# Down products of two weight tiles summed in one PSUM bank, in the feed-forward part of a two-layer kernel

## The chip, the cores and the metric

One core of one Trainium2 chip runs the whole program in one launch. The time is microseconds of the device, from the first to the last instruction and what lies around them; lower is better. Three runs of the kernel before gave 1873.21, 1873.23 and 1874.83 us, a median of 1873.23 us.

## The reference

Two layers on x, 1024 tokens of 512 numbers, in fp32. The change lies in the last part, the gated feed-forward of layer 1 (`lora(x, w, a, b)` is `x @ w.T + (x @ a.T) @ b.T`, of rank 16):

```python
x = x + L0_attention(norm(x)) + L0_ffn(norm(x))
xn = layernorm(x)
gate = lora(xn, gate_w, gate_a, gate_b)      # 512 -> 1376
up = lora(xn, up_w, up_a, up_b)              # 512 -> 1376
hidden = silu(gate) * up
x = x + L1_attention(xn) + lora(hidden, down_w, down_a, down_b)   # 1376 -> 512
```

## The kernel before, in words

`build` runs `layer0`, `layer1` (attention) and `gated` (the feed-forward part) one after the other; only `gated` is touched. Each engine has its own instruction list, written out by hand, and semaphores order them; no planner is at work. The residual stays in SBUF as `resid`, eight token tiles of 128 by 512. The normed input stands transposed in `xth` and `xtl`. Every fp32 product is made of three: a value is split in a high part of type fp32r and a low part, the rest, and `products` (lines 66 to 71) issues high x high, high x low and low x high into one PSUM range. All matmuls of the part come from lines 69, 70 and 71, apart from the folds and transposes.

The 1376 hidden rows are FT = 11 weight tiles of 128 rows (the last has 96). For each tile j the steps are:

- Loads. SP fetches gate, up and down weights of tile j to `raw`, 256 KB each, slot `3 * (j % 2) + which`. Each load waits for `w_split`, that is, for the low part of the same piece of tile j - 2.
- Folds. TensorE multiplies the low-rank factors (L1682 for gate and up, four small matmuls each; L1686 for down, one matmul of 512 columns), into bank 6 or 7 by turns. A fold waits until the fold two before it has been added. VectorE adds the bank to `raw` (L1824, `fold_added`).
- Splits. ScalarE copies `raw` to `wh` (L1765, `high`), GpSimd subtracts to `wl` (L1875, `low`). Both buffers have six slots, two tiles of three pieces.
- Gate and up. For each half b of the tokens TensorE issues 12 products for gate and 12 for up, into banks 2b and 2b + 1: 48 matmuls in all.
- Hidden. ScalarE makes silu from the gate bank (L1771), VectorE multiplies the up bank by it to `hid` (L1832), ScalarE copies to `hidh` (L1779), GpSimd subtracts to `hidl` (L1882). `hidh` and `hidl` hold two tiles.
- Down. For each of the eight token tiles t, three products (128 x 512 output) go into bank 4 + t % 2, and VectorE adds the bank to `resid[:, t, :]` (L1858). The products of t wait for the addition of t - 2; those of t = 0 for all eight additions of the tile before.

The order of TensorE in the loop over j is: gate and up of j + 1, folds 0 and 1 of tile j + 2 (gate, up), down of j, fold 2 of tile j + 2 (down). VectorE has the same order: hid of j + 1, fold additions 0 and 1, eight residual additions, fold addition 2. ScalarE has silu and hidh of j + 1, then `high` of the three pieces of j + 2; GpSimd hidl of j + 1, then `low` of the three. After the last tile SP writes each row tile of `resid` out when its last addition is done.

Of the kernel before, what the change touches and what calls it, by code (L numbers as in the profile page):

```python
# [15 lines left out]
ALU = mybir.AluOpType  # L16
# [7 lines left out]
P = 128  # L24
# [1550 lines left out]
        sp.dma_start(raw[0:n, k, :], src).then_inc(arrived, 16)  # L1575


def gated(nc, a, keep):
    ctx = ExitStack()
    with ctx:  # L1580
        def sb(name, shape, dt=F32):
            return ctx.enter_context(nc.sbuf_tensor(name, shape, dt))
# [4 lines left out]
        resid, xth, xtl = keep["resid"], keep["xth"], keep["xtl"]  # L1587
        ps = ctx.enter_context(nc.psum_tensor("ps2", [P, 8, 512], F32))
        raw, low0 = keep["raw"], keep["rot"]
        wh, wl = sb("wh2", [P, 6, BLK], F32R), sb("wl2", [P, 6, BLK], F32R)  # L1590
        sg, hid = sb("sg", [P, NB, BLK]), sb("hid", [P, NB, BLK])
        hidh, hidl = sb("hidh", [P, 2, S], F32R), sb("hidl", [P, 2, S], F32R)

        araw, identf = keep["araw"], keep["identf"]
        REST, FP = FH - BEGIN, FT * P
# [21 lines left out]
        def rows(j):  # L1617
            return FLAST if j == FT - 1 else P
# [2 lines left out]
            return (arep[:, c0:c1, :].rearrange("p c (k r) -> p c k r", r=RANK),  # L1621
                    araw[:, c0:c1, :].unsqueeze(2).to_broadcast([P, c1 - c0, RROWS // RANK, RANK]))

        def tile(buf, j, which):

            k = 3 * (j % 2) + which
            return buf[:, k, 0:DT * rows(j)] if which < 2 else buf[0:rows(j), k, :]

        def fold_bank(j, which):

# [5 lines left out]
        @block.sync  # L1636
        def _(sp):
            sp.wait_ge(l_zero, 1)
            for r in range(3):
                sp.dma_start(lraw[RS * r:RS * r + RANK, DB_COLS], a["down_b"]).then_inc(l_in[0], 16)  # L1640
            for r in range(3):
                band = slice(RS * r, RS * r + RANK)
                for which, name in enumerate(("gate", "up")):
                    sp.dma_start(lraw[band, which * REST:(which + 1) * REST], a[name + "_b"][:, BEGIN:FH]).then_inc(l_in[1], 16)
            for j in range(2, FT):
                for which in range(3):
                    sp.wait_ge(w_split, 3 * j + (which - 5))
                    load_chunk(sp, a, raw, j, j % 2, which, rows(j), raw_in[3 * (j % 2) + which])
            for t in range(ST):
                sp.wait_ge(added, ST * (FT - 1) + t + 2)  # L1650
                sp.dma_start(a["out"].rearrange("(t p) d -> p t d", p=P)[:, t, :], resid[:, t, :]).then_inc(out_done, 16)
            sp.wait_ge(out_done, 16 * ST)

        @block.tensor
        def _(pe):
            pe.sem_inc(down_filled, 1)

            def turn_a(i):
                bank, c0, c1 = A_TILES[i]
                pe.wait_ge(*((gu_spread, 1) if i < 2 else (down_spread, 1)))  # L1660
# [28 lines left out]
            def gate_up(j, between=()):  # L1689
                n, par = rows(j), j % 2  # L1690
                for b in range(NB):
                    if between:
                        between[b]()
                    if j:
                        pe.wait_ge(hid_made, j * 2 + (b - 1))
                    for which in range(2):
                        if b == 0:
                            pe.wait_ge(w_split, 3 * j + which + 1)
                        k = 3 * par + which
                        w3h = wh[:, k, 0:DT * n].rearrange("p (d n) -> p d n", d=DT)  # L1700
                        w3l = wl[:, k, 0:DT * n].rearrange("p (d n) -> p d n", d=DT)
                        out = ps[0:n, 2 * b + which, :]
                        for d in range(DT):
                            last = products(pe, out, (w3h[:, d, :], w3l[:, d, :]),
                                            (xth[:, d, b * BLK:(b + 1) * BLK], xtl[:, d, b * BLK:(b + 1) * BLK]), d == 0, d == DT - 1)
                    last.then_inc(gu_filled, 1)

            def down(j):
                n, par = rows(j), j % 2
                if j == 0:  # L1710
                    pe.wait_ge(a_low, len(A_TILES))
                pe.wait_ge(hid_low, 2 * j + 2)
                pe.wait_ge(w_split, 3 * j + 3)
                for t in range(ST):
                    if not (j == 0 and t < 2):
                        pe.wait_ge(added, ST * j + max(1, t))
                    products(pe, ps[:, 4 + t % 2, :], (hidh[0:n, par, t * P:(t + 1) * P], hidl[0:n, par, t * P:(t + 1) * P]),
                             (wh[0:n, 3 * par + 2, :], wl[0:n, 3 * par + 2, :]), True, True).then_inc(down_filled, 1)

            def more_turns():  # L1720
                turn_a(2)
# [10 lines left out]
                fold(j, which)  # L1732
            turn_a(4)
            fold(1, 2)
            for j in range(FT):
                if j + 1 < FT:
                    gate_up(j + 1)
                if j + 2 < FT:
                    fold(j + 2, 0)
                    fold(j + 2, 1)  # L1740
                down(j)
                if j + 2 < FT:
                    fold(j + 2, 2)

        @block.scalar
        def _(act):
# [10 lines left out]
            def high(j, which):  # L1757
                f = 3 * j + which
                act.wait_ge(fold_added, f + 1)
                if j >= 2:  # L1760
                    if which < 2:
                        act.wait_ge(gu_filled, 2 * j - 2)
                    else:
                        act.wait_ge(down_filled, ST * j - (ST - 1))
                nc.scalar.activation(tile(wh, j, which), tile(raw, j, which), ACT.Copy).then_inc(w_high, 1)  # L1765

            def silu(j):
                n = rows(j)
# [2 lines left out]
                    nc.scalar.activation(sg[0:n, b, :], ps[0:n, 2 * b, :], ACT.Silu).then_inc(silu_done, 1)  # L1771

            def hidden(j):
                n, par = rows(j), j % 2
                for b in range(NB):
                    act.wait_ge(hid_made, 2 * j + (b + 1))
                    if j >= 2:
                        act.wait_ge(down_filled, ST * j - (ST - 1))
                    nc.scalar.activation(hidh[0:n, par, b * BLK:(b + 1) * BLK], hid[0:n, b, :], ACT.Copy).then_inc(hid_high, 1)  # L1779

            high(0, 0)
            high(0, 1)
# [7 lines left out]
            hidden(0)  # L1790
            high_a(4)
            high(1, 2)
            for j in range(FT):
                if j + 1 < FT:
                    silu(j + 1)
                    hidden(j + 1)
                if j + 2 < FT:
                    for which in range(3):
                        high(j + 2, which)

        @block.vector
        def _(dve):
            dve.sem_inc(added, 1)
            nc.vector.memset(lraw[:], 0.0).then_inc(l_zero, 1)  # L1804
            band = slice(2 * RS, RROWS)
            nc.vector.tensor_copy(stb[:], low0[0:RROWS, 0:2 * BEGIN]).then_inc(b_high, 1)
# [12 lines left out]
            def add(j, which):  # L1819
                f = 3 * j + which  # L1820
                dve.wait_ge(fold_filled, f + 1)
                if j >= 2:
                    dve.wait_ge(raw_in[3 * (j % 2) + which], 16 * (j // 2))
                nc.vector.tensor_tensor(tile(raw, j, which), fold_bank(j, which), tile(raw, j, which), ALU.add).then_inc(fold_added, 1)  # L1824

            def hidden(j):
                n = rows(j)
# [18 lines left out]
            add(1, 2)  # L1846
            dve.wait_ge(gu_high, 1)
            nc.vector.tensor_tensor(stc[band, GU_COLS], lraw[band, GU_COLS], stc[band, GU_COLS].bitcast(F32), ALU.subtract).then_inc(gu_low, 1)
            for j in range(FT):
                if j + 1 < FT:  # L1850
                    hidden(j + 1)
                if j + 2 < FT:
                    add(j + 2, 0)
                    add(j + 2, 1)
                dve.wait_ge(added, ST * j + 1)
                for t in range(ST):
                    dve.wait_ge(down_filled, ST * j + (t + 2))
                    nc.vector.tensor_tensor(resid[:, t, :], ps[:, 4 + t % 2, :], resid[:, t, :], ALU.add).then_inc(added, 1)  # L1858
                if j + 2 < FT:
                    add(j + 2, 2)  # L1860

        @block.gpsimd
        def _(pool):
# [3 lines left out]
            def low(j, which):  # L1867
                f = 3 * j + which
                pool.wait_ge(w_high, f + 1)
                if j >= 2:  # L1870
                    if which < 2:
                        pool.wait_ge(gu_filled, 2 * j - 2)
                    else:
                        pool.wait_ge(down_filled, ST * j - (ST - 1))
                nc.gpsimd.tensor_tensor(tile(wl, j, which), tile(raw, j, which), tile(wh, j, which).bitcast(F32), ALU.subtract).then_inc(w_split, 1)  # L1875

            def hidden(j):
                n, par = rows(j), j % 2
                for b in range(NB):
                    pool.wait_ge(hid_high, 2 * j + (b + 1))  # L1880
                    cols = slice(b * BLK, (b + 1) * BLK)
                    nc.gpsimd.tensor_tensor(hidl[0:n, par, cols], hid[0:n, b, :], hidh[0:n, par, cols].bitcast(F32), ALU.subtract).then_inc(hid_low, 1)  # L1882

            for j, which in ((0, 0), (0, 1), (0, 2), (1, 0), (1, 1)):
                low(j, which)
            hidden(0)
            low(1, 2)
            for j in range(FT):
                if j + 1 < FT:
                    hidden(j + 1)  # L1890
                if j + 2 < FT:
                    for which in range(3):
                        low(j + 2, which)


# [84 lines left out]
```

## Time and profile before

| | |
|---|---|
| span of the profiled execution | 1872.5 us |
| its own time | 1874.25 us |
| mean granted clock of TensorE | 0.974 of full speed |
| TensorE matmul busy | 1738.1 us (93%) |
| VectorE busy | 1219.5 us (65%) |
| ScalarE busy | 734.8 us (39%) |
| GpSimd busy | 696.2 us (37%) |
| feed-forward part | about 1636 to 1872.5 us |

PE is TensorE, PEld its weight load (beside the matmuls), DVE VectorE, ACT ScalarE, POOL GpSimd, SPq the queue of SyncE. Matmuls are pipelined, so the records of neighbours overlap: what counts is the distance from start to start. Text in brackets behind a record is the idle time of the engine before it and what ended it.

### The profile page before, as it was taken

How to read it: one execution, taken by the hardware profiler on the slowest of the kernel's cores; microseconds unless marked ns; L12 is line 12 of the kernel's file. 1: busy time of each engine (PE TensorE's matmuls, PEld its weight loads, DVE VectorE, ACT ScalarE, POOL GpSimd, SP SyncE). 2: the span in 40 equal slices, each digit the busy share in tenths (PEclk: the TensorE clock that was granted, in tenths of full speed). 3: DMA queues.
4: the chain of work that ended last, by engine and by line, in shares of the span. 5: the costliest groups of instructions: out<-in, count | busy, mean ns of one | idle time of the engine just before them, and what ended most of it. 6: DMA issues, size and time to landing. Idle time of an engine off the chain costs nothing. (4 is left out here: it accounts for less than half of the span.)

```text
span 1872.5 us, 34346 instructions
## 1 busy us (share of the span) xinstructions
PE 1738.1 (93%) x11175; PEld 1288.9 (69%) x11175; DVE 1219.5 (65%) x2274; ACT 734.8 (39%) x1546; POOL 696.2 (37%) x806
## 2 busy tenths in 40 slices
PE   4988999999978999999999999999999999989998
PEld 3643343333756887887887878878878878767776
DVE  7778888854476666676676676676676576554444
ACT  4424455567014514514515515415425425432211
POOL 3002422115055355354354255255265254132332
PEclk9988999999989999999999999999999999989999
DMA  5000000000020000000001001001001001021101
GB/s 136 1 1 2 2 2 2 2 2 12 1 71 24 18 18 24 18 17 29 13 17 30 12 18 35 7 18 35 6 18 41 1 18 52 1 56 41 34 30 45
DMA packets 30797, 42.45 MB, mean 23 GB/s; under 512 B 11493, under 2 KB 12741, under 8 KB 30645
## 3 DMA queue, kind: packets, MB, share of 16 engines
q1 hardware_dynamic: 30666, 40.55, 7.6%
q8 instruction: 101, 1.65, 0.3%
q14 instruction: 30, 0.25, 0.0%
HBM read 38.25 MB, written 2.10 MB: 22 GB/s over the span
## 5 line engine op out<-in xcount | busy, mean ns | idle before, releaser
L1460 DVE TENSOR_TENSOR ptnl<-ps,ptnh 128x512 fp32r<-128x512 f32 (+1 forms) x320 | 203.8, 637 | 135.7 <-ACT ptnh L1378 130.0
L1378 ACT ACTIVATE ptnh<-ps 128x512 fp32r<-128x512 f32 (+1 forms) x320 | 177.6, 555 | 268.2 <-PE ps L1304 265.0
L69 PE MATMUL ps<-xth,wh 128*128 128x512 f32 (+1 forms) x560 | 224.9, 402 | 5.7 <-POOL wl L1875 4.1
L670 ACT ACTIVATE pt<-ps 128x512 f32<-128x512 f32 x288 | 171.8, 597 | 134.1 <-PE ps L485 83.9
L71 PE MATMUL ps<-xth,wl 128*128 128x512 f32 (+1 forms) x560 | 222.3, 397 | 0.0
L70 PE MATMUL ps<-xtl,wh 128*128 128x512 f32 (+1 forms) x560 | 222.1, 397 | 0.0
L978 POOL TENSOR_TENSOR wl<-wl,onehot 128x256 f32 (+1 forms) x128 | 94.0, 734 | 324.7 <-DVE onehot L802 315.1
L818 DVE TENSOR_REDUCE negm<-ps 128x128 f32 (+14 forms) x256 | 184.1, 753 | 43.4 <-PE ps L463 39.7
L1448 DVE TENSOR_REDUCE negm<-ps 128x1 f32<-128x768 f32 (+3 forms) x224 | 183.5, 819 | 37.4 <-PE ps L1282 34.8
L69 PE MATMUL ps<-ptnh,vh 128*128 128x256 f32 x576 | 183.7, 319 | 10.2 <-DVE ptnl L1460 9.7
L71 PE MATMUL ps<-ptnh,vl 128*128 128x256 f32 x576 | 161.3, 280 | 0.0
L70 PE MATMUL ps<-ptnl,vh 128*128 128x256 f32 x576 | 160.7, 279 | 0.0
L69 PE MATMUL ps<-kth,qth 128*128 128x512 f32 (+2 forms) x352 | 141.5, 402 | 5.0 <-DVE rot L1434 2.7
L1405 ACT ACTIVATE plong<-ps,negm 128x1024 f32<-128x1024 f32 (+3 forms) x128 | 121.9, 952 | 47.6 <-DVE negm L1448 46.5
L1550 POOL TENSOR_SCALAR pshort<-pshort,rinv 128x128 f32<-128x128 f32 (+3 forms) x64 | 34.1, 533 | 279.0 <-DVE rinv L1485 279.0
L1304 PE MATMUL ps<-identf,plong 128*128 128x128 f32 x832 | 128.6, 274 | 4.2 <-DVE resid L1478 2.1
L497 PE MATMUL ps<-pt,vaug 128*32 128x128 f32 x2304 | 125.2, 290 | 3.1 <-ACT acc_sb L683 2.5
L1550 POOL TENSOR_SCALAR plong<-plong,rinv 128x1024 f32<-128x1024 f32 (+3 forms) x64 | 61.5, 961 | 178.4 <-DVE rinv L1485 178.4
L71 PE MATMUL ps<-kth,qtl 128*128 128x512 f32 (+2 forms) x352 | 127.1, 361 | 0.0
L70 PE MATMUL ps<-ktl,qth 128*128 128x512 f32 (+2 forms) x352 | 127.1, 361 | 0.0
L69 PEld LDWEIGHTS ps<-xth,wh 128*128 128x128 f32 (+1 forms) x560 | 106.1, 189 | 29.2 <-DVE hid L1832 2.4
L69 PEld LDWEIGHTS ps<-ptnh,vh 128*128 128x128 f32 x576 | 109.7, 190 | 22.5 <-DVE ptnl L1460 16.9
(212 smaller groups left out, 3926.5 us busy)
## 6 DMA issues: line engine op xcount, KB each, us to landing
raw<-in_w SPq DMA_DIRECT2D x48, 256.0 KB, 2.6
raw<-in_wo SPq DMA_DIRECT2D x32, 256.0 KB, 2.5
raw<-in_gate_main SPq DMA_DIRECT2D x10, 256.0 KB, 2.6
raw<-in_up_main SPq DMA_DIRECT2D x10, 256.0 KB, 2.8
raw<-in_down_main SPq DMA_DIRECT2D x10, 256.0 KB, 2.6
resid<-in_x SPq DMA_DIRECT2D x4, 512.0 KB, 5.2
out<-resid SPq DMA_DIRECT2D x8, 256.0 KB, 2.0
wl<-in_wq SPq DMA_DIRECT2D x1, 1024.0 KB, 7.9
```

The costliest lines, as they stand in the source:

```text
L69: pe.matmul(out, lh, rh, start=first, stop=False)
L70: pe.matmul(out, lh, rl, start=False, stop=False)
L71: return pe.matmul(out, ll, rh, start=False, stop=last)
L497: last = pe.matmul(ps[32 * j:32 * j + 32, ACCB, 0:P], vaug[:, kt, :], pt[:, place(t, kt, odd), j * P:(j + 1) * P], start=kt == 0, stop=kt ...
L670: nc.scalar.activation(pt[:, at, :], ps[:, TB[at], :], ACT.Exp).then_inc(exp_done, 1)
L818: nc.vector.tensor_reduce(negm[:, t % 2, bass.ds(h, 1)], ps[:, m_bank(t, j):m_bank(t, j) + 4 // m_slots(t), :].rearrange("p b c -> p (b c) ...
L1304: last = nc.tensor.transpose(ps[:, b, (2 * (kk - k) + i) * P:(2 * (kk - k) + i + 1) * P], pbuf(2 * j + i)[:, kk * P:(kk + 1) * P], identf[:])
L1378: nc.scalar.activation(ptnh[:, i % PT_RING, 0:w], ps[:, b, 0:w], ACT.Copy).then_inc(high_ready, 1)
L1405: nc.scalar.activation(pbuf(n), src, ACT.Exp, bias=negm[:, n:n + 1], accum_out=rowsum[:, n:n + 1]).then_inc(exp_ready, 1)
L1448: nc.vector.tensor_reduce(negm[:, i:i + 1], qk_banks(i)[:, 0:(t + 1) * P], AX.X, ALU.max, negate=True).then_inc(max_ready, 1)
L1460: nc.vector.tensor_tensor(ptnl[:, i % PT_RING, 0:w], ps[:, b, 0:w], ptnh[:, i % PT_RING, 0:w].bitcast(F32), ALU.subtract).then_inc(low_rea ...
L1550: nc.gpsimd.tensor_scalar(pbuf(n - 1), pbuf(n - 1), rinv[:, n - 1:n], 1.0, ALU.mult, ALU.mult)
```

## The change

Down products go in groups of weight tiles, `DOWN`. `BEFORE[i]` lists the tiles whose gate and up precede group i. For each token tile the products of all tiles of a group accumulate in one bank (the first of them starts it, the last stops it), and one addition follows. Four weight tiles of down weights (`wdh`, `wdl`, new) and of `hidh`, `hidl` are kept; `wh` and `wl` shrink to four slots. The three folds of a tile now stand together behind gate and up, on every engine, and so do their additions and splits. The products of t = 0 no longer wait for the last addition before. The extra count of one on `added` and `down_filled` goes.

```diff
+DOWN = ((0,), (1, 2), (3, 4), (5, 6), (7, 8), (9, 10))
+BEFORE = ((1,), (2, 3), (4, 5), (6, 7), (8, 9, 10), ())
+HSLOTS = 4
...
-        wh, wl = sb("wh2", [P, 6, BLK], F32R), sb("wl2", [P, 6, BLK], F32R)
+        wh, wl = sb("wh2", [P, 4, BLK], F32R), sb("wl2", [P, 4, BLK], F32R)
+        wdh, wdl = sb("wdh", [P, HSLOTS, BLK], F32R), sb("wdl", [P, HSLOTS, BLK], F32R)
-        hidh, hidl = sb("hidh", [P, 2, S], F32R), sb("hidl", [P, 2, S], F32R)
+        hidh, hidl = sb("hidh", [P, HSLOTS, S], F32R), sb("hidl", [P, HSLOTS, S], F32R)
...
+        def folded_after(j):
+            return 2 if j == 1 else j + 2
+        def slot_free(eng, j):
+            if j >= HSLOTS:
+                eng.wait_ge(down_filled, ST * next(i + 1 for i, group in enumerate(DOWN) if j - HSLOTS in group))
+        def part_free(eng, j, which):
+            if which == 2:
+                slot_free(eng, j)
+            elif j >= 2:
+                eng.wait_ge(gu_filled, 2 * j - 2)
...
-            def down(j):
+            def down(i, members):
...
-                pe.wait_ge(hid_low, 2 * j + 2)
-                pe.wait_ge(w_split, 3 * j + 3)
+                pe.wait_ge(hid_low, 2 * members[-1] + 2)
+                pe.wait_ge(w_split, 3 * members[-1] + 3)
                 for t in range(ST):
-                    if not (j == 0 and t < 2):
-                        pe.wait_ge(added, ST * j + max(1, t))
-                    products(pe, ps[:, 4 + t % 2, :], (hidh[0:n, par, t * P:(t + 1) * P], hidl[0:n, par, t * P:(t + 1) * P]),
-                             (wh[0:n, 3 * par + 2, :], wl[0:n, 3 * par + 2, :]), True, True).then_inc(down_filled, 1)
+                    if not (i == 0 and t < 2):
+                        pe.wait_ge(added, ST * i + t - 1)
+                    for j in members:
+                        n, slot = rows(j), j % HSLOTS
+                        last = products(pe, ps[:, 4 + t % 2, :], (hidh[0:n, slot, t * P:(t + 1) * P], hidl[0:n, slot, t * P:(t + 1) * P]),
+                                        (wdh[0:n, slot, :], wdl[0:n, slot, :]), j == members[0], j == members[-1])
+                    last.then_inc(down_filled, 1)
+            def fold_tile(j):
+                if j < FT:
+                    for which in range(3):
+                        fold(j, which)
...
-            for j in range(FT):
-                if j + 1 < FT:
-                    gate_up(j + 1)
-                if j + 2 < FT:
-                    fold(j + 2, 0)
-                    fold(j + 2, 1)
-                down(j)
-                if j + 2 < FT:
-                    fold(j + 2, 2)
+            for i, members in enumerate(DOWN):
+                for j in BEFORE[i]:
+                    gate_up(j)
+                    fold_tile(folded_after(j))
+                down(i, members)
+                if i == 0:
+                    fold_tile(3)
... (ScalarE, VectorE and GpSimd: the same loop over DOWN and BEFORE)
+            for i in range(len(DOWN)):
+                for j in BEFORE[i]:
+                    hidden(j)
+                    add_tile(folded_after(j))
+                if i:
+                    dve.wait_ge(added, ST * i)
                 for t in range(ST):
-                    dve.wait_ge(down_filled, ST * j + (t + 2))
+                    dve.wait_ge(down_filled, ST * i + t + 1)
                     nc.vector.tensor_tensor(resid[:, t, :], ps[:, 4 + t % 2, :], resid[:, t, :], ALU.add).then_inc(added, 1)
+                if i == 0:
+                    add_tile(3)
```

## Rows read from the trace of the kernel before

**Rows 1.** The page: busy time by engine, and the output transfers.

```profile
PE 1738.1 (93%) x11175; PEld 1288.9 (69%) x11175; DVE 1219.5 (65%) x2274; ACT 734.8 (39%) x1546; POOL 696.2 (37%) x806
...
out<-resid SPq DMA_DIRECT2D x8, 256.0 KB, 2.0
```

**Rows 2.** Groups, 1636.4 to 1872.5 us: busy us, mean ns | idle before, releaser.

```profile
L1858 DVE TENSOR_TENSOR resid<-ps,resid 128x512 f32<-128x512 f32 x88 | 59.7, 688 | 14.3 <-PE ps L71 14.1
...
L69 PE MATMUL ps<-wh,hidh 128*128 128x512 f32 (+1 forms) x88 | 38.8, 441 | 11.6 <-DVE resid L1858 9.7
```

**Rows 3.** Waits, 1636.4 to 1872.5 us: who <- for whom: us in total, times, longest.

```profile
PEld ps L69 <- DVE resid L1858: 28.7, 55, 1.4
```

**Rows 4.** Timeline, 1715 to 1743 us: start, us, engine, line, what.

```profile
1716.21 1.00 PE L1682 MATMUL ps<-stc,sta 96*128 96x128 f32 x8
1716.41 0.60 ACT L1771 ACTIVATE sg<-ps 128x512 f32<-128x512 f32 x1 [4.98 <-PE ps L71]
...
1717.04 0.69 DVE L1832 TENSOR_TENSOR hid<-ps,sg 128x512 f32<-128x512 f32 x1 [4.88 <-ACT sg L1771]
1717.06 0.45 PE L69 MATMUL ps<-wh,hidh 128*128 128x512 f32 x1
...
1717.65 1.28 DVE L1824 TENSOR_TENSOR raw<-ps,raw 128x512 f32<-128x512 f32 x2
...
1718.84 1.28 DVE L1858 TENSOR_TENSOR resid<-ps,resid 128x512 f32<-128x512 f32 x2
...
1719.58 0.50 PE L69 MATMUL ps<-wh,hidh 128*128 128x512 f32 x1 [0.91 <-DVE resid L1858]
...
1721.33 0.50 PE L69 MATMUL ps<-wh,hidh 128*128 128x512 f32 x1
...
1721.66 0.40 PE L70 MATMUL ps<-wl,hidh 128*128 128x512 f32 x1
...
1724.57 0.40 PE L1686 MATMUL ps<-stc,sta 96*128 96x512 f32 x1
...
1725.37 0.68 DVE L1824 TENSOR_TENSOR raw<-ps,raw 128x512 f32<-128x512 f32 x1
...
1735.95 1.01 PE L1682 MATMUL ps<-stc,sta 96*128 96x128 f32 x8
```

**Rows 5.** Timeline of PE: down of tiles 0, 8, 9 and 10, ends.

```profile
1677.55 0.45 PE L69 MATMUL ps<-wh,hidh 128*128 128x512 f32 x1
...
1685.07 0.40 PE L1686 MATMUL ps<-stc,sta 96*128 96x512 f32 x1
...
1835.51 0.46 PE L69 MATMUL ps<-wh,hidh 128*128 128x512 f32 x1
...
1842.77 0.40 PE L1686 MATMUL ps<-stc,sta 96*96 96x512 f32 x1
...
1854.14 0.39 PE L69 MATMUL ps<-wh,hidh 128*128 128x512 f32 x1
...
1862.34 0.47 PE L69 MATMUL ps<-wh,hidh 96*128 96x512 f32 x1 [0.88 <-DVE resid L1858]
...
1868.89 0.39 PE L71 MATMUL ps<-wh,hidl 96*128 96x512 f32 x1
```

**Rows 6.** Timeline of PE: a fold's wait, the opening's longest, and two in attention.

```profile
1532.70 0.39 PE L69 MATMUL ps<-k0h,qth 128*128 128x256 f32 x1 [1.05 <-ACT plong L1405]
...
1534.20 0.58 PE L69 MATMUL ps<-k0h,qth 128*128 128x256 f32 x1 [0.80 <-ACT plong L1405]
...
1660.69 0.66 PE L1682 MATMUL ps<-stb,sta 96*128 96x128 f32 x4 [0.39 <-DVE raw L1824]
...
1664.06 0.77 PE L69 MATMUL ps<-xth,wh 128*128 128x512 f32 x1 [2.13 <-POOL wl L1875]
```

**Rows 7.** Stretches: us, busy us of each engine, PEclk, DMA share, GB/s.

```profile
1534.00:1537.40 3.40, 3.20 (x10) 2.61 (x10) 0.70 (x4) 1.07 (x6) 1.12 (x2) 0.50 0.02 5
...
1716.99:1724.57 7.58, 6.48 (x28) 4.25 (x27) 6.34 (x10) 2.36 (x5) 5.05 (x4) 1.00 0.24 59
```

More of the change, by code:

```diff
@@ L1622, in spread, with raw_tile, part_tile @@
                     araw[:, c0:c1, :].unsqueeze(2).to_broadcast([P, c1 - c0, RROWS // RANK, RANK]))
-        def tile(buf, j, which):
+        def raw_tile(j, which):
             k = 3 * (j % 2) + which
-            return buf[:, k, 0:DT * rows(j)] if which < 2 else buf[0:rows(j), k, :]
+            return raw[:, k, 0:DT * rows(j)] if which < 2 else raw[0:rows(j), k, :]
+        def part_tile(parts, j, which):
+            gate_up_part, down_part = parts
+            if which < 2:
+                return gate_up_part[:, 2 * (j % 2) + which, 0:DT * rows(j)]
+            return down_part[0:rows(j), j % HSLOTS, :]
+        HIGH, LOW = (wh, wdh), (wl, wdl)
+        def folded_after(j):
[8 more added lines that the diff above has]
+                eng.wait_ge(gu_filled, 2 * j - 2)
         def fold_bank(j, which):
@@ L1649, in _ @@
             for t in range(ST):
-                sp.wait_ge(added, ST * (FT - 1) + t + 2)
+                sp.wait_ge(added, ST * (len(DOWN) - 1) + t + 1)
                 sp.dma_start(a["out"].rearrange("(t p) d -> p t d", p=P)[:, t, :], resid[:, t, :]).then_inc(out_done, 16)
@@ L1655, in _ @@
         def _(pe):
-            pe.sem_inc(down_filled, 1)
             def turn_a(i):
@@ L1698, in gate_up @@
                             pe.wait_ge(w_split, 3 * j + which + 1)
-                        k = 3 * par + which
+                        k = 2 * par + which
                         w3h = wh[:, k, 0:DT * n].rearrange("p (d n) -> p d n", d=DT)
@@ L1706, in gate_up @@
                     last.then_inc(gu_filled, 1)
-            def down(j):
-                n, par = rows(j), j % 2
-                if j == 0:
+            def down(i, members):
+                if i == 0:
                     pe.wait_ge(a_low, len(A_TILES))
-                pe.wait_ge(hid_low, 2 * j + 2)
-                pe.wait_ge(w_split, 3 * j + 3)
+                pe.wait_ge(hid_low, 2 * members[-1] + 2)
+                pe.wait_ge(w_split, 3 * members[-1] + 3)
                 for t in range(ST):
-                    if not (j == 0 and t < 2):
-                        pe.wait_ge(added, ST * j + max(1, t))
-                    products(pe, ps[:, 4 + t % 2, :], (hidh[0:n, par, t * P:(t + 1) * P], hidl[0:n, par, t * P:(t + 1) * P]),
-                             (wh[0:n, 3 * par + 2, :], wl[0:n, 3 * par + 2, :]), True, True).then_inc(down_filled, 1)
+                    if not (i == 0 and t < 2):
[9 more added lines that the diff above has]
+                        fold(j, which)
             def more_turns():
@@ L1759, in high @@
                 act.wait_ge(fold_added, f + 1)
[L1760 to L1765, printed above, removed]
+                part_free(act, j, which)
+                nc.scalar.activation(part_tile(HIGH, j, which), raw_tile(j, which), ACT.Copy).then_inc(w_high, 1)
             def silu(j):
@@ L1773, in hidden @@
             def hidden(j):
-                n, par = rows(j), j % 2
+                n = rows(j)
                 for b in range(NB):
                     act.wait_ge(hid_made, 2 * j + (b + 1))
-                    if j >= 2:
-                        act.wait_ge(down_filled, ST * j - (ST - 1))
-                    nc.scalar.activation(hidh[0:n, par, b * BLK:(b + 1) * BLK], hid[0:n, b, :], ACT.Copy).then_inc(hid_high, 1)
+                    slot_free(act, j)
+                    nc.scalar.activation(hidh[0:n, j % HSLOTS, b * BLK:(b + 1) * BLK], hid[0:n, b, :], ACT.Copy).then_inc(hid_high, 1)
             high(0, 0)
@@ L1792, in _, with high_tile @@
             high(1, 2)
[L1793 to L1797, printed above, removed]
-                    for which in range(3):
-                        high(j + 2, which)
+            def high_tile(j):
+                if j < FT:
+                    for which in range(3):
+                        high(j, which)
+            for i in range(len(DOWN)):
+                for j in BEFORE[i]:
+                    silu(j)
+                    hidden(j)
+                    high_tile(folded_after(j))
+                if i == 0:
+                    high_tile(3)
         @block.vector
         def _(dve):
-            dve.sem_inc(added, 1)
             nc.vector.memset(lraw[:], 0.0).then_inc(l_zero, 1)
@@ L1823, in add @@
                     dve.wait_ge(raw_in[3 * (j % 2) + which], 16 * (j // 2))
-                nc.vector.tensor_tensor(tile(raw, j, which), fold_bank(j, which), tile(raw, j, which), ALU.add).then_inc(fold_added, 1)
+                nc.vector.tensor_tensor(raw_tile(j, which), fold_bank(j, which), raw_tile(j, which), ALU.add).then_inc(fold_added, 1)
             def hidden(j):
@@ L1848, in _, with add_tile @@
             nc.vector.tensor_tensor(stc[band, GU_COLS], lraw[band, GU_COLS], stc[band, GU_COLS].bitcast(F32), ALU.subtract).then_inc(gu_low, 1)
[L1849 to L1855, printed above, removed]
+            def add_tile(j):
+                if j < FT:
+                    for which in range(3):
+                        add(j, which)
+            for i in range(len(DOWN)):
+                for j in BEFORE[i]:
+                    hidden(j)
+                    add_tile(folded_after(j))
+                if i:
+                    dve.wait_ge(added, ST * i)
                 for t in range(ST):
-                    dve.wait_ge(down_filled, ST * j + (t + 2))
+                    dve.wait_ge(down_filled, ST * i + t + 1)
                     nc.vector.tensor_tensor(resid[:, t, :], ps[:, 4 + t % 2, :], resid[:, t, :], ALU.add).then_inc(added, 1)
-                if j + 2 < FT:
-                    add(j + 2, 2)
+                if i == 0:
+                    add_tile(3)
         @block.gpsimd
@@ L1869, in low @@
                 pool.wait_ge(w_high, f + 1)
[L1870 to L1875, printed above, removed]
+                part_free(pool, j, which)
+                nc.gpsimd.tensor_tensor(part_tile(LOW, j, which), raw_tile(j, which), part_tile(HIGH, j, which).bitcast(F32), ALU.subtract).then_inc(w_split, 1)
             def hidden(j):
-                n, par = rows(j), j % 2
+                n, slot = rows(j), j % HSLOTS
                 for b in range(NB):
@@ L1881, in hidden @@
                     cols = slice(b * BLK, (b + 1) * BLK)
-                    nc.gpsimd.tensor_tensor(hidl[0:n, par, cols], hid[0:n, b, :], hidh[0:n, par, cols].bitcast(F32), ALU.subtract).then_inc(hid_low, 1)
+                    nc.gpsimd.tensor_tensor(hidl[0:n, slot, cols], hid[0:n, b, :], hidh[0:n, slot, cols].bitcast(F32), ALU.subtract).then_inc(hid_low, 1)
             for j, which in ((0, 0), (0, 1), (0, 2), (1, 0), (1, 1)):
@@ L1887, in _, with low_tile @@
             low(1, 2)
[L1888 to L1891, printed above, removed]
+            def low_tile(j):
+                if j < FT:
                     for which in range(3):
-                        low(j + 2, which)
+                        low(j, which)
+            for i in range(len(DOWN)):
+                for j in BEFORE[i]:
+                    hidden(j)
+                    low_tile(folded_after(j))
+                if i == 0:
+                    low_tile(3)
 def _constants():
```

## The prediction

> **What bounds the kernel now.** First the span and the busy shares: TensorE works 93% of the span of 1872.5 us [rows 1], so the question is where it stands still around the change. The change touches only the feed-forward part, so I read next the groups of instructions of its stretch, 1636 to 1873 us [rows 2]. A product with xth or xtl and one with hidh or hidl have the same size; the reader is to see 88 instructions of each kind of the latter (11 row tiles of the weights times 8 row tiles of the tokens) and 88 VectorE additions of 688 ns, one for every three products. The waits for these additions are 9.7 us at the matmuls [rows 2] and 28.7 us at the weight loads [rows 3]; the two overlap, so this shows who is waited for but not how much time is lost. For that I took the timeline of one row tile [rows 4].
>
> In gate and up TensorE issues a product every 0.232 us: 49 products lie between the third fold product at 1724.57 and the next first fold at 1735.95, 11.38 us [rows 4]. 24 down products at that step are 5.57 us. They take from 1717.06 to 1724.57, 7.51 us. Two causes are in the rows. The first two token tiles' products are issued by 1718.50, and the third waits to 1719.58, since VectorE has two fold additions ahead (1717.65, 1.28 us) and then starts the first residual addition at 1718.84. After that two banks alternate, and a pair of token tiles goes round in 1.75 us (1719.58 to 1721.33) in place of 6 x 0.232 = 1.39: three products, the last one's end, an addition of 0.69 us, and the next products of that bank.
>
> **What the change removes.** Excess over the smooth 5.57 us, tile by tile:
> - Tiles 0 to 7: 7.52 us from 1677.55 to 1685.07 [rows 5], and the same 7.51 in [rows 4]; 8 x 1.95 = 15.6 us.
> - Tile 8: 7.26 us (1835.51 to 1842.77) [rows 5], 1.7 us.
> - Tiles 9 and 10, with no gate and up between them: from 1854.14 to 1868.89 + 0.23, 14.98 us against 11.14, 3.8 us [rows 5]. In it TensorE waits 0.88 us at 1862.34, because tile 10's first products ask for all eight additions of tile 9.
> Together 21.1 us.
>
> With two row tiles in one bank a token tile has six products, 1.39 us. The bank is asked for again one token tile later, 1.39 us after its last product is issued; its last product's end and the addition take 0.16 + 0.04 + 0.69 = about 0.9 us (the last product of [rows 5] is 0.39 long where the step is 0.23; additions from [rows 2]). 0.5 us is left over, so the five groups of two run at the smooth step. That the additions fall from 88 to 48 saves 27.5 us of VectorE, which is not on the path. The number of products stays.
>
> **What it adds.** The third fold product of a tile (down weights) moves from behind the down products to right behind the first two folds. There are only two fold banks, so it waits for the addition of the first fold, and that addition is queued on VectorE behind the second hid product, which waits for silu, which waits for the last up product. Before, nothing waited on this chain, because 24 down products lay between. From [rows 4], with the first fold product issued at 1716.21: silu 1716.41 to 1717.02, hid from 1717.04, fold addition from 1717.65, 0.68 long, to 1718.33, and 0.05 us to wake TensorE. The eight products of the first two folds are issued by 1717.06. So TensorE now stands from 1717.06 to 1718.38, 1.32 us, and restarts with 0.34 in place of 0.23 us (as 1721.33 to 1721.66), 0.11 more: 1.43 us. Behind the waiting product on TensorE's queue stand the next tile's gate and up or a down group; nothing else can go. This happens after gate and up of tiles 1 to 8, for tiles 2 and 4 to 10: 8 x 1.43 = 11.4 us. For tile 3 the fold comes behind down of tile 0: its first addition starts 0.8 us after the last down product is issued (1725.37 against 1724.57 [rows 4]) and ends 0.68 later; the eight products cover 0.85, so 0.7 + 0.1 = 0.8 us.
>
> No row shows this wait in this place. Its nearest rows are the same wait in the opening, 0.39 us at 1660.69, and the longest wait in this part for a chain of several engines, 2.13 us at 1664.06 [rows 6]. With these ends eight of them cost 3 to 17 us (the upper end is 1871 us in the end); I take 1.43, since each link of the chain has its own row in [rows 4].
>
> Down of tile 0 stays alone and keeps the old rhythm, but the fold additions are out of its way: three pairs at 1.75 (the first 1.65) and a last of 1.5 are 6.6 us, 1.1 over the smooth 5.57.
>
> **What costs nothing, and why.** In the groups (1,2) to (7,8) all six inputs of ahead tiles are ready: the last member's hidl is made while the next tile's gate and up run (11.1 us against about 4 us for two hidh and two hidl). In the last group, hidl of tile 10 lies behind the down group (7,8), 11 us. ScalarE and GpSimd now wait in the middle of high and low of tiles 5, 7 and 9 for a down group to free its slot, and silu of the next tile is queued behind that on ScalarE; but this silu needs gate and up's first half, 5.6 us after the group's end, and ScalarE needs 0.6 us. SP's loads wait for w_split only: the down loads of tiles 7 and 9 come some 11 us later than now, and have over 20 us until their fold. If one of these covers were gone, it would show as a wait of the fold addition on a DMA or of the down products on POOL. The end is the same: the last addition ends 0.9 us after the last product is issued, then the output transfer, 2.0 us [rows 1].
>
> **Sum.** 21.1 - 11.4 - 0.8 - 1.1 = 7.8 us. The profiled execution took 1874.25 us (1.75 around its span), so it would be 1866.4; the median of the runs shown is 1873.23, 1.0 lower, and 7.8 us less is 1865.4 us.
>
> **The clock.** In the down stretch with its waits of 1.1 and three of 0.35 us the granted clock stays 1.00; but at 1532.70 and 1534.20, waits of 1.05 and 0.80 us with four short products between them, it fell to 0.50 for 3.4 us; the same happened before 1664.06 after a wait of 2.13 us [rows 6, 7]. At 0.50, the lower of the levels (1.2 instead of 2.4 GHz), a product steps 0.43 us, so a fall costs 1.4 to 1.7 us. The new wait of 1.32 us, behind eight short fold products and ahead of a single one, lies between these cases. The Trainium skill ("TensorE: Matmul & The Clock Gate", "A second HAM failure mode: psum-queue depth-cycling") says that frequent small idle times between groups of products that cycle through PSUM banks can make the clock swing; by it the kernel before should swing in its down products, and the change would win more there. The trace disagrees in that place (1.00) and agrees at 1534. The same page ("Why this matters for your kernels") warns only of idle gaps longer than any here; by that rule no fall comes and the sum stands, though at 1534 the trace has one after shorter gaps.
>
> **Rivals.**
> - The clock falls behind some of the eight new waits. For: the rows at 1532 to 1537. Against: a stretch with 1.95 us of standing per tile never fell in ten tiles. One to four falls at 1.6 us: 1867 to 1872 us.
> - Slower side: it falls behind most of them. From five falls on (5 x 1.6 = 8.0) the gain is gone; with all eight, 12.8 - 7.8 = 5 us slower, 1878 us. Against it is also that at 1532 to 1534 two waits stand close together and here one.
> - The new wait doesn't come, or is as short as in the opening (0.39 + 0.11, 8 x 0.5 = 4 us): 1858 us. Against it: the order of the queues.
> - The groups of two don't run smooth, and each pair of token tiles still loses 0.35 us to the additions: 5 x 4 x 0.35 = 7 us, which leaves 0.8 us of the gain, 1872.4 us. Against it: the 0.5 us left over per token tile.
>
> **How the numbers follow.** Forecast (no fall) 0.66; one to four falls 0.17; five or more 0.08; short wait 0.04; groups not smooth 0.05. Faster or slower is told from 0.2%, 3.7 us, about what a measurement of this kernel resolves: the bounds are 1869.5 and 1877 us. Faster: 0.66 + 0.04 + 0.12 for one or two falls, 0.82. Same: three or four falls 0.05, five to seven 0.04, groups not smooth 0.05, 0.14. Slower: all eight, 0.04. The likeliest alone is 1864 to 1867.5 (the spread of the runs, and 0.2 us per wait). The range takes in three falls upwards and half the way to the short wait downwards: 1861.5 to 1871.
>
> **What would show it.** In the profile after: a wait of TensorE at the third fold (L1686's line) on VectorE's raw addition, eight times 1.2 to 1.4 us; no waits inside groups of two, each 48 products in 11.1 us; VectorE's residual additions 48 with waits for TensorE before nearly each. Wrong would be: no wait at the fold, waits of TensorE for resid in the groups, a clock of 0.50 anywhere from 1680 us on, or waits for POOL or a DMA there.

## The result, and the profile after

The changed kernel takes 1864.7 us (median of 5 runs, 1861.4 to 1867.2), against 1873.23 us; the ratio is 0.9951, with a 95% interval of 0.9937 to 0.9966. The forecast was 1865.4 us.

The span of the profiled execution falls from 1872.5 to 1862.9 us, 9.6 us. Some of that is not the change's: the whole program's runs differ by a few us, and the part before the loop is the same. The clean measure is the stretch that the change rewrites, from the first fold product of tile 2 to the last product of the kernel. Before it goes from 1676.70 to 1868.89, 192.19 us (the end is in [rows 5]; the start is the row `1676.70 1.01 PE L1682` of the same timeline). After, the timeline of TensorE has these ends:

```profile
1676.01 1.01 PE L1711 MATMUL ps<-stc,sta 96*128 96x128 f32 x8
...
1859.34 0.39 PE L71 MATMUL ps<-wdh,hidl 96*128 96x512 f32 x1
```

183.33 us, 8.86 less. The start is 0.69 us earlier than before (noise of what precedes), and the tail is alike: 3.61 us from the last product to the end of the span before, 3.56 after. I use this stretch below, since the spread of the part before it does not touch it. The kernel before has one trace, so its 192.19 us is a single reading; of the changed kernel there is a second one in run 5.

The groups of the feed-forward part, to be held against [rows 2] (line numbers moved: L1858 is now L1895, L1686 is L1715, L1682 is L1711):

```profile
L69 PE MATMUL ps<-wdh,hidh 128*128 128x512 f32 x88 | 34.7, 394 | 0.3
...
L1895 DVE TENSOR_TENSOR resid<-ps,resid 128x512 f32<-128x512 f32 x48 | 33.2, 692 | 27.5 <-PE ps L71 27.3
...
L1715 PE MATMUL ps<-stc,sta 96*128 96x512 f32 (+1 forms) x11 | 5.3, 484 | 9.8 <-DVE raw L1857 9.8
```

The reader is to see that idle time moved from one group to another: the first down products had 11.6 us of it before them and have 0.3; the third fold product had none and has 9.8. VectorE's additions, 48 now, wait for TensorE, 27.3 us instead of 14.1: VectorE is early now where it was late.

The waits of the same stretch, to be held against [rows 3]:

```profile
ACT wdh L1795 <- PE ps L71: 30.9, 3, 10.3
...
PEld ps L1715 <- DVE raw L1857: 11.0, 9, 1.3
PE ps L1715 <- DVE raw L1857: 9.8, 9, 1.2
...
PEld ps L69 <- DVE resid L1895: 2.1, 6, 0.5
```

Nine waits at the third fold are the new term. Three waits of ScalarE of 10.3 us are the slot waits of tiles 5, 7 and 9. They are the longest entry of these and cost nothing: no row has TensorE waiting for ScalarE's chain behind them. The 28.7 us of the weight loads for residual additions are down to 2.1, all in group 0.

Then the timeline of TensorE around group 1, against [rows 4]. Its rows: the first two folds, the third fold with its wait, the first down product, the first gate product after the group, the next folds.

```profile
1711.83 1.00 PE L1711 MATMUL ps<-stc,sta 96*128 96x128 f32 x8
1714.01 0.50 PE L1715 MATMUL ps<-stc,sta 96*128 96x512 f32 x1 [1.17 <-DVE raw L1857]
1714.34 0.39 PE L69 MATMUL ps<-wdh,hidh 128*128 128x512 f32 x1
...
1725.28 0.40 PE L69 MATMUL ps<-xth,wh 128*128 128x512 f32 x1
...
1736.47 1.00 PE L1711 MATMUL ps<-stc,sta 96*128 96x128 f32 x8
```

The fold chain is 2.18 us from the first to the third fold product (forecast 2.17), and 0.33 us pass from the third fold product to the next product (the restart). The group of two tiles takes 10.94 us for 48 products, 0.228 each, with no wait inside; gate and up take 11.19. The chain that ended last shows what stands behind the wait (the rows left out are the second hid product, which starts at 1712.66, and short issue times):

```profile
1712.03 0.61 ACT sg L1801
...
1713.27 0.69 DVE raw L1857
1713.96 0.04 issue
1714.01 0.50 PE ps L1715
```

Last, the clock in the first and the last of five stretches of the loop (columns as in [rows 7]); it is 1.00 in all five:

```profile
1672.00:1700.00 28.00, 25.20 (x116) 19.50 (x114) 11.65 (x18) 7.43 (x13) 10.57 (x9) 1.00 0.20 62
...
1820.00:1859.00 39.00, 39.00 (x171) 30.63 (x170) 13.06 (x19) 4.69 (x8) 5.25 (x5) 1.00 0.10 38
```

Added up by kind, the 8.86 us come out whole (start to start, the last product's step included, from the two timelines of TensorE): the down products take 82.40 us before and 61.32 after, 21.08 less; the folds 9.66 and 21.78, 12.12 more; gate and up 100.36 and 100.46, 0.10 more.

### The profile page after: what moved, and what is told of

It is laid out like the page before. It is cut to its first block and busy times, and to the rows that moved or that the text cites. A ratio compares the mean times of both kernels' runs of the same rounds, so it can differ in the third digit from the quotient of the medians.

```text
span 1862.9 us, 34285 instructions
## 1 busy us (share of the span) xinstructions
PE 1729.4 (93%) x11175; PEld 1292.7 (69%) x11175; DVE 1196.1 (64%) x2234; ACT 735.2 (39%) x1546; POOL 697.8 (37%) x806
```

## The experiments

Runs 1 to 4 were measured beside the kernel before, whose median there was 1874.77 us, not 1873.23. Where a run has a ratio to it, the ratio times 1873.23 puts its time on the scale of the result above. Runs 4, 5 and 6 are single executions, and their readings are those of their traces.

The theory (A): the shared bank takes the additions off TensorE's path, and the new place of the third fold gives more than half of it back. Its rivals: the waits at the fold are covered anyway (B), the gain comes from the new order and not from the bank (B again, run 2), the clock falls behind the waits (C), the groups of two are near the additions' pace (D).

**1. The third fold later.** The product is owed until the next 12 gate products or the next group's first token tile have been issued:

```diff
-                    for which in range(3):
-                        fold(j, which)
+                    fold(j, 0)
+                    fold(j, 1)
+                    owed.append(j)
...
+                        if b == 0 and which == 0:      # in gate_up
+                            late_fold()
...
+                    if t == LATE_AT[i > 0]:            # in down; LATE_AT = (6, 0)
+                        late_fold()
... (VectorE: the third addition behind the residual addition of that token tile)
```

> The changed kernel, with the third fold product of a tile issued later: behind the first 12 gate products of the next tile, or behind the first token tile of a down group (in group 0 behind the seventh). Everything else as changed. Theory A (the nine waits of TensorE at the third fold, 1.17 us and a slow restart each, are lost time): 8 x 1.43 + 0.8 = 12.2 us less, some 0.5 given back in group 0, so about 1853 us; no wait at the third fold in the trace. Rival B (the next gate and up or down products would wait anyway, for hid, hidl or the weights' low parts): the wait moves to them and the time stays within 3 us of 1864.7.

Measured: 1855.0 us (median of 6), a ratio to the kernel before of 0.9892 (0.9875 to 0.9908); on the scale of the result, this is 1853.0 us. From its timeline:

```profile
1707.52 1.01 PE L1712 MATMUL ps<-stc,sta 96*128 96x128 f32 x8
...
1708.36 0.44 PE L69 MATMUL ps<-wdh,hidh 128*128 128x512 f32 x1
...
1709.79 0.40 PE L1716 MATMUL ps<-stc,sta 96*128 96x512 f32 x1
...
1710.15 0.68 DVE L1913 TENSOR_TENSOR resid<-ps,resid 128x512 f32<-128x512 f32 x1
```

The third fold (L1716) follows six down products without a wait of the matmul, and TensorE is busy without a gap from 1700 to 1840 us. The stretch goes from 1674.07 to 1847.01, 172.94 us, 10.4 less than the changed kernel, where 11.7 were expected. Of the 1.3 us that are missing, 0.4 are in group 0: VectorE starts the residual additions behind two fold additions there, as in the kernel before (one wait of 0.94 us at 1677.43), and this gives back 0.9 us, not 0.5. Tile 3's first two folds take 1.11 us where 0.84 is usual, 0.27 more. Some 0.55 us are spread over gate, up and down products behind the folds, which start a little slower. B is out: from group 1 on no product waits in the place of the fold. This is also the best version: its interval lies below that of the changed kernel (0.9875 to 0.9908 against 0.9937 to 0.9966).

**2. The order alone.** Groups of one tile:

```diff
-DOWN = ((0,), (1, 2), (3, 4), (5, 6), (7, 8), (9, 10))
-BEFORE = ((1,), (2, 3), (4, 5), (6, 7), (8, 9, 10), ())
+DOWN = ((0,), (1,), (2,), (3,), (4,), (5,), (6,), (7,), (8,), (9,), (10,))
+BEFORE = ((1,), (2,), (3,), (4,), (5,), (6,), (7,), (8,), (9,), (10,), ())
```

> The changed kernel, with eleven groups of one tile instead of one of one and five of two: the new order of folds without the shared bank. Theory A: against the kernel before, 12.2 us of waits at the third fold are added; the residual additions no longer stand behind two fold additions, so that each down stretch loses 1.08 us instead of 1.95, and tile 10 does not wait for all of tile 9: 12.6 instead of 21.1 us, 8.5 less. 1873.2 + 12.2 - 8.5 = 1877 us, 12 us more than the changed kernel. Rival B (the gain comes from the order and the deeper slots, not from the shared bank): at or below 1866 us.

Measured: 1880.3 us (median of 12), ratio 1.0026 (1.0016 to 1.0037), on the scale of the result 1878.1 us; the stretch (1671.73 to 1868.96) is 197.23 us, 5.0 more than before and 13.9 more than the changed kernel, where 3.7 and 12 were forecast. Tile 3's down stretch and what precedes it:

```profile
1736.90 0.50 PE L1715 MATMUL ps<-stc,sta 96*128 96x512 f32 x1 [1.17 <-DVE raw L1857]
...
1737.23 0.40 PE L69 MATMUL ps<-wdh,hidh 128*128 128x512 f32 x1
...
1738.95 0.50 PE L69 MATMUL ps<-wdh,hidh 128*128 128x512 f32 x1 [0.18 <-DVE resid L1895]
...
1740.69 0.49 PE L69 MATMUL ps<-wdh,hidh 128*128 128x512 f32 x1
...
1743.94 0.40 PE L69 MATMUL ps<-xth,wh 128*128 128x512 f32 x1
```

Pairs of token tiles go round in 1.74 us as before, and the down stretch takes 6.71 us (1737.23 to 1743.94) in place of 7.51: the order takes away the stall behind two fold additions, 0.8 us a tile, but costs 1.43 at the fold. Tiles 8 and 9 have no folds between gate and up and their down products, and there the third token tile still waits 0.64 and 0.61 us; in all, the down stretches stand 13.9 us over the smooth step where 12.6 were forecast, which is the miss. Rival B (1866 us or less) is out: by itself the order makes the kernel slower; the bank is what gains.

**3. A longer wait.** The third fold waits for one addition more:

```diff
-                    pe.wait_ge(fold_added, f - 1)
+                    pe.wait_ge(fold_added, f if which == 2 and j >= 2 else f - 1)
```

> The changed kernel, with the third fold product waiting for the second fold addition too, so that each of its nine waits is 0.6 us longer (1.8 us in place of 1.2). Theory A (the wait counts one for one, and the clock holds): 9 x 0.6 = 5.4 us more, 1870.1 us, granted clock 1.00 from 1672 us on. Rival C (the clock is near its edge): it falls to 0.50 behind some or all of the waits, 1.6 us more for each, up to 1884 us, and rows of 0.50 stand there.

Measured: 1877.1 us (median of 12), ratio 1.0010 (0.9999 to 1.0020), on the scale of the result 1875.1 us: 10 us more than the changed kernel, not 5.4. The stretch, 1675.32 to 1871.36, is 12.7 us longer. The waits are not all alike: seven are 1.76 or 1.77 us, tile 3's is 1.14 and tile 10's 1.51. One wait with the slow products behind it, one without, tile 10's, and two windows:

```profile
1743.73 0.50 PE L1715 MATMUL ps<-stc,sta 96*128 96x512 f32 x1 [1.76 <-DVE raw L1857]
...
1745.04 0.63 PE L69 MATMUL ps<-xth,wh 128*128 128x512 f32 x1
1745.47 0.63 PE L70 MATMUL ps<-xtl,wh 128*128 128x512 f32 x1
...
1759.56 0.50 PE L1715 MATMUL ps<-stc,sta 96*128 96x512 f32 x1 [1.76 <-DVE raw L1857]
...
1825.51 0.47 PE L1715 MATMUL ps<-stc,sta 96*96 96x512 f32 x1 [1.51 <-DVE raw L1857]
```

```profile
1744.60:1747.60 3.00, 3.00 (x8) 2.32 (x7) 0.36 (x1) 0.63 (x1) 3.00 (x4) 0.50 0.18 27
...
1826.80:1829.00 2.20, 2.20 (x7) 1.71 (x6) 0.00 (x0) 0.57 (x1) 2.20 (x4) 0.50 0.00 0
```

Some 0.9 us behind the wait the products' step goes from 0.23 to 0.43 us, at a granted clock of 0.50 (1.2 GHz). Such stretches stand behind five of the nine waits (at 1680, 1704, 1745, 1786 and 1827 us): four of the seven of 1.76 us, and the one of 1.51. The waits account for 5.2 us (tile 10's grew by 0.46) and the falls for the other 7.5: the gate and up behind a fall take 12.70 us instead of 11.15, the down products of tile 0 7.91 instead of 6.64. So C is real, and the shortest wait in this place with a fall behind it is 0.34 us longer than the 1.17 us of the changed kernel.

The three waits of 1.76 us without a fall (1718.55, 1759.56, 1800.59) are not like the others in two ways: a down group follows them, where gate and up follow four of the five with a fall, and each comes next after a wait that had a fall. No run separates the two.

**4. One bank.** `ps[:, 4 + t % 2, :]` becomes `ps[:, 4, :]` in `gated`, and the products of t wait for the addition of t - 1:

```diff
-                    if not (i == 0 and t < 2):
-                        pe.wait_ge(added, ST * i + t - 1)
+                    if not (i == 0 and t < 1):
+                        pe.wait_ge(added, ST * i + t)
```

> The changed kernel, with all down products in bank 4, so that each token tile waits for the addition of the one before: this shows the whole way from the last product of a token tile to the next product in the same bank, 0.9 us by the forecast, which two banks hide behind 1.39 us of products. Theory A: 36 token tiles in the groups of two and 7 in group 0 lose 0.9 + 0.11 for the restart, about 1.0 each: 36 + 6 = 42 us more, about 1907 us. Rival D (the way is longer than 1.39 us, and the groups of two are not smooth): over 1.5 us per token tile, 1925 us or more.

Measured: 1921.2 us, 56.3 us more in the stretch (239.66). A token tile of group 1 goes round in 2.44 us, 1.07 more than its six products at 0.228:

```profile
1729.17 0.50 PE L69 MATMUL ps<-wdh,hidh 128*128 128x512 f32 x1 [0.85 <-DVE resid L1895]
...
1731.61 0.50 PE L69 MATMUL ps<-wdh,hidh 128*128 128x512 f32 x1 [0.78 <-DVE resid L1895]
```

This is the 1.0 us of theory A, a little larger, and D is out: the way that two banks have to hide is shorter than 1.39 us. In the changed kernel itself the third token tile of group 1 starts at 1717.12 and the addition that frees its bank ends at 1716.69, 0.43 us before.

Of the 14 us beyond the 42 some 4 are the size: groups 1 to 3 grew by 7.58, 7.65 and 7.65 us, 1.09 for each of seven token tiles where 1.0 was taken. The other 10 or 11 are the clock (an estimate, from these rows and from what group 0 and the last two groups took more): 0.50 from about 1681 us, early in group 0, to 1701 us, and again from 1902 us on. The windows, and the product at which it falls the second time:

```profile
1682.00:1698.00 16.00, 11.88 (x27) 7.42 (x28) 5.34 (x9) 0.47 (x1) 1.56 (x2) 0.50 0.16 49
1700.00:1850.00 150.00, 125.51 (x539) 95.98 (x537) 37.86 (x57) 27.02 (x46) 40.44 (x33) 1.00 0.11 31
...
1900.00:1916.00 16.00, 12.86 (x30) 8.05 (x29) 2.77 (x4) 0.00 (x0) 0.00 (x0) 0.57 0.22 82
```

```profile
1902.20 0.74 PE L69 MATMUL ps<-wdh,hidh 128*128 128x512 f32 x1 [0.78 <-DVE resid L1895]
```

**5. The changed kernel once more.** No edit.

> The changed kernel once more, unchanged, to see whether the clock ever falls behind the waits of 1.17 us. Theory A (it holds there; the clock falls only behind longer waits, as the 1.76 us of the longer-wait experiment): granted clock 1.00 from 1672 us to the end, and again 183.3 us from the first fold product of tile 2 to the last product. Rival C (some falls, by chance of phase): a stretch of 0.50 behind at least one of the eight waits, and some 1.5 us more of that length for each.

Measured: 1863.3 us. The stretch goes from 1674.53 to 1857.96, 183.43 us; eight waits of 1.17 (the last 1.04) and one of 0.54, and a clock of 1.00 in each window from 1672 to 1858 us. In two executions there are sixteen of the longer waits and no fall; run 6 below has eight more, with a clock of 1.00 throughout.

**6. The old wait at the first token tile.** The changed line is `pe.wait_ge(added, ST * i + max(0, t - 1))`.

> The changed kernel with the old wait at the first token tile: it waits for all additions of the group before, not for all but the last. It bears only between groups 4 and 5, which follow each other. Theory A: TensorE stands there for about 0.9 us less the products that it otherwise has, and restarts slowly: 1.0 us more, 184.3 us from the first fold product of tile 2 to the last product, and one wait of some 0.8 us for the residual addition at about 1848.5 us. Rival (the wait is hidden, since VectorE has half as many additions): no wait there and 183.3 us.

Measured: 1865.9 us; the stretch, 1676.03 to 1860.52, is 184.49 us, 1.1 more than in the two traces of the changed kernel, with the one wait:

```profile
1849.63 0.47 PE L69 MATMUL ps<-wdh,hidh 128*128 128x512 f32 x1 [0.88 <-DVE resid L1895]
```

## Why the prediction was right

Step by step, by the stretch that lost 8.86 us where 7.8 were forecast:

- **The 21.1 us removed**: no wait for residual additions is left in the groups of two, as forecast. Run 2 puts back the pairs' rhythm of 1.74 us. The forecast left 0.5 us to spare per token tile; the rows have 0.43 at the first turn.
- **The wait at the third fold, 8 x 1.43 us**: 2.18 us from first to third fold product, less the 0.85 us in which the eight products are issued, are 1.33 us; the bracket says 1.17, because it counts from the end of the record before, 0.16 us later. The restart adds 0.10, together 1.43. Tile 3's bracket says 0.54, with 1.54 us between the folds, where 1.53 was worked out. All folds together take 12.12 us more, against 12.2. Run 1 takes these waits away and gets 10.4 us. The reading of a chain of queues from single rows of before (silu, hid, fold addition) was good to 0.01 us.
- **Group 0, 6.6 us**: 6.64 (1678.51 to 1685.15).
- **Mis-sized: the step of the down products in a group of two.** I took 0.232 us from gate and up, 11.14 us a group. They take 10.94, 10.90, 10.90 and, for the last two groups together, 21.94 us: 1.0 us less in all, which is nearly the whole difference of 1.06 us. Why they step faster no run tells.
- **Edits costed at nothing**: the slot waits on ScalarE, the later loads and splits left no wait of TensorE. Run 6 gives the t = 0 wait its price, 1.1 us, which I had in the 3.8 us of tiles 9 and 10.
- **The clock**: it held, as the likeliest case had it. But the chance was a judgement between two rows (the kernel before stands 1.95 us in eight tiles, not in ten as the rival has it), and run 3 shows how near the edge was. That the wait would stay below that edge was not worked out, so this part is in some measure luck. With waits longer by 0.6 us the change was worth nothing, by a ratio of 1.0010.

The forecast of the total, 1865.4 against 1864.7 us, is nearer than the spread of the runs allows to claim; the 8.86 against 7.8 us is the fair comparison.

## What to carry to other kernels

When an engine's instruction moves ahead in its queue, ask what it now waits for. Here a product that had been free, since 24 others stood before it, came to stand behind silu, hid and an addition, and took back more than half the gain. Put an instruction with a late input behind work that is ready (six products, 1.43 us, were enough in run 1). Summing two tiles in a bank is worth its while when the products per bank (here 1.37 us) outlast the way from the last product through the addition to the next product (1.07 us with the restart in run 4); doubling once was enough, and the remaining additions cost nothing in the groups of two.

## What the runs showed of the hardware

In run 3 the clock fell to 0.50 behind four of seven waits of 1.76 us and behind the one of 1.51 us. It did not fall behind the other three of 1.76 us, nor behind any of the 24 waits of 1.04 to 1.17 us in the same place of the changed kernel (twice) and of run 6. Each fall ahead of gate and up cost 1.55 us.

In run 4 the clock stayed at 0.50 for 16 us where three products and a wait of 0.78 us alternated. It held at 1.00 from 1702 to 1902 us, although waits of the same length stood between every six down products there. In groups 1 to 3 there are seven such waits in a row, and then 48 gate and up products without a wait; groups 4 and 5 follow each other, and the clock fell at the twelfth wait in a row (1902.20). A wait's cost is therefore not its length alone: what stands around it counts too. What exactly decides is left open.

Down products in groups of two step by 0.227 to 0.229 us and gate and up products by 0.232 to 0.233, at the same clock and size. No run tells why.
